# Biases written into PSUM banks, three places for expert weights, and another order of projections in a four-layer gated transformer

**Profile.** One profiled execution on the slowest core, in us unless ns is written; L12 is line 12 of the kernel. 1 busy time (PEld: TensorE's weight loads), 2 busy tenths in 40 slices (PEclk: granted clock), 3 DMA queues, 4 the chain that ended last, 5 costly groups with the idle time before them and its releaser, 6 DMA issues.

```text
span 1808.2 us, 29321 instructions
## 1 busy us (share of the span) xinstructions
PE 1406.7 (78%) x9774; PEld 1011.9 (56%) x9800; DVE 1084.9 (60%) x2366; ACT 735.7 (41%) x1458; POOL 640.6 (35%) x681
## 2 busy tenths in 40 slices
PE   1599949997995497988996599647699864995876
PEld 1255549854553396878883355526588632554433
DVE  6366673356868443645526588683356564887797
ACT  2155644424883132332321178413244222882432
POOL 4463340015610315654305474013833351732000
PEclk9999969996998698999998799967899985998988
DMA  8997120079924103322114997112452496950001
GB/s 269 227 158 90 20 82 1 1 238 167 128 34 154 53 24 117 119 99 78 34 55 150 245 121 94 56 62 61 115 156 87 140 177 158 117 73 1 0 12 36
DMA packets 142797, 181.23 MB, mean 100 GB/s; under 512 B 21632, under 2 KB 110592, under 8 KB 142656
## 3 DMA queue, kind: packets, MB, share of 16 engines
q0 software_dynamic: 77472, 94.96, 30.6%
q1 hardware_dynamic: 65216, 84.81, 14.4%
HBM read 120.96 MB, written 50.07 MB: 95 GB/s over the span
## 4 chain that ended last, share of the span: by engine, by line
PE 54%; DVE 15%; another core or an unknown queue 8%; DMA 7%; issue 6%; POOL 4%; ACT 4%; SPq 1%; DVEq 0%; POOLq 0%; ACTq 0%
PE PS L878 6%; PE PS L818 6%; PE PS L853 3%; PE PS L1051 3%; PE PS L1049 3%; PE PS L1050 3%; DVE nm L1731 3%; PE PS L1027 2%; PE PS L1026 2%; PE PS L1028 2%; PE PS L1037 2%; DMA stack<-mt 2%; PE PS L828 2%; DMA stack<-qk_parts 2%
## 5 line engine op out<-in xcount | busy, mean ns | idle before, releaser
L1731 DVE TENSOR_REDUCE nm<-PS 128x2 f32<-128x512 f32 x512 | 336.2, 681 | 136.0 <-PE PS L818 60.6
L818 PE MATMUL PS<-stack 48*128 48x256 f32 x1024 | 142.6, 360 | 81.1 <-DVE nm L1731 39.7
L818 PEld LDWEIGHTS PS<-stack 48*128 48x128 f32 x1024 | 86.0, 207 | 167.7 <-DVE nm L1731 87.6
L558 POOL DMA_DIRECT2D stack<-mt x128 | 71.3, 557 | 300.4 <-ACT mt L1317 298.3
L1308 ACT ACTIVATE probs<-PS 128x512 f32<-128x512 f32 x256 | 139.0, 594 | 57.6 <-PE PS L861 32.2
L1308 ACT ACTIVATE xng<-PS 128x512 f32<-128x512 f32 x256 | 139.0, 595 | 47.6 <-PE PS L861 27.3
L1408 ACT ACTIVATE hh<-PS 128x512 fp32r<-128x512 f32 x117 | 65.9, 597 | 190.7 <-PE PS L1037 153.4
L1403 ACT ACTIVATE hn<-PS 128x512 f32<-128x512 f32 x117 | 70.1, 600 | 168.6 <-PE PS L1028 136.7
L654 POOL TENSOR_TENSOR whi<-wslot,zero 128x4096 fp32r<-128x4096 f32 (+1 forms) x12 | 63.6, 5303 | 206.3 <-PE PS L1051 204.8
L1049 PE MATMUL PS<-whi,hh 128*128 x468 | 134.7, 288 | 0.0
L1050 PE MATMUL PS<-whi,hl 128*128 x468 | 134.7, 288 | 0.0
(11 more groups left out here) (293 smaller groups left out, 3357.0 us busy)
## 6 DMA issues: line engine op xcount, KB each, us to landing
stack<-qk_parts POOLq DMA_DIRECT2D x128, 256.0 KB, 4.2
qk_parts<-stack SPq DMA_DIRECT2D x32, 512.0 KB
qk_parts<-q_parts SPq DMA_DIRECT2D x32, 512.0 KB, 9.2
stack<-qk_parts POOLq DMA_DIRECT2D x128, 128.0 KB, 3.8
wslot<-W_dram POOLq DMA_DIRECT2D x16, 1024.0 KB, 7.8
ys_sorted<-yo SPq DMA_DIRECT2D x78, 128.0 KB
wide<-ctxT_dram SPq DMA_DIRECT2D x16, 512.0 KB, 7.3
wslot<-W_dram POOLq DMA_DIRECT2D x16, 512.0 KB, 5.1
```

The lines of the kernel that those rows point to most:

```text
L818: mm = pe.matmul(PS[:, (2 * t + h) % 3, qt * S:(qt + 1) * S], q[rows, qt * P:(qt + 1) * P], kk[rows], start=(l > 0 or qt == 0), stop=(l > ...
L1731: nc.vector.tensor_reduce(nm[:, j % 2, at:at + 2], PS[:, (2 * t + h) % 3, :].rearrange("p (q n) -> p q n", q=2), AX.X, ALU.max, negate=Tru ...
```

**Starting point.**

| what | value |
|---|---|
| median of 3 runs | 1799.63 us (1799.36 to 1800.49) |
| the profiled execution | 1809.97 us, span 1808.2 us |
| TensorE busy, share of the span | 1406.7 us, 78% |
| VectorE | 1084.9 us, 60% |
| ScalarE | 735.7 us, 41% |
| GpSimd | 640.6 us, 35% |
| expert tiles of layer 1, about | 617 to 945 us from the span's start |
| from there to the first scores of layer 2's attention | 945 to 1030 us |
| expert tiles of layer 2, about | 1240 to 1422 us |
| from there to the first scores of layer 3's attention | 1422 to 1518 us |

**Task.**

```python
x = x + tanh(g_xattn[l]) * xattn_l(layernorm(x), ctx)   # l = 0..3, 16 heads of 16
x = x + tanh(g_ffn[l])   * ffn_l(layernorm(x))
# xattn: softmax(q k^T / 4) v, then Wo; layers 1 and 3 have biases on q, k, v
# ffn_1, ffn_2: the two best experts e of a token, weighted by a softmax:
h = gelu(x @ W1[e] + b1[e])
y = h @ W2[e] + b2[e]
# ffn_3: weights rounded to -1, 0, 1 after division by mean(abs(W))
```

**Modification.**

- Biases: they are stored in 128 equal rows for each expert. ScalarE writes b1 into the PSUM bank ahead of the first product of a tile and VectorE writes b2 ahead of the second; the products add to what lies there. The hidden banks alternate between two pairs. A few products ahead of the stage fill the banks once.
- Weights: three places instead of two for the split weights; from the third expert on, the raw weights land in the place of the low part. The load of expert e waits for the end of expert e-3.
- The gathers after the experts wait for the stores of tiles that hold rows, by a count in a table, and no longer for all 39.
- Layers 2 and 3: another order of the projections; V copies (layer 1 too) and the norm ahead of the queries go from VectorE to ScalarE. The bias of V is added after the attention.
- Layer 3: its feed-forward weights are loaded after three quarters of the residual adds, ahead of the stores of the last two groups of queries, and their sums stand between the queries of groups 1 and 2.

```diff
+        def place(e):
+            return (e + 1) % 3
+        def w_hi(e):
+            return weights[:, place(e), 0]
+        def w_lo(e):
+            return weights[:, place(e), 1]
+        def w_raw(e):
+            return wslot[:, e] if e < 2 else w_lo(e).bitcast(F32)
...
+            def load_ternary():
+                sp.wait_ge(y_done[2], 24)
+                sp.dma_start(wslot[:, 0, 0:2048].rearrange("p (c h) -> p c h", c=KC),
+                             io["W1_3"].rearrange("(c p) h -> p c h", p=P)).then_inc(w0_in, 16)
+                sp.dma_start(wslot[:, 1, 0:2048].rearrange("p (j d) -> p j d", d=D),
+                             io["W2_3"].rearrange("(j p) d -> p j d", p=P)).then_inc(w0_in, 16)
...
-                if l == 3:
-                    sp.wait_ge(y_done[2], FED[2])
-                    sp.dma_start(wslot[:, 0, 0:2048].rearrange("p (c h) -> p c h", c=KC),
-                                 io["W1_3"].rearrange("(c p) h -> p c h", p=P)).then_inc(w0_in, 16)
-                    sp.dma_start(wslot[:, 1, 0:2048].rearrange("p (j d) -> p j d", d=D),
-                                 io["W2_3"].rearrange("(j p) d -> p j d", p=P)).then_inc(w0_in, 16)
...
+                    def load_biases(e):
+                        nc.gpsimd.dma_start(biases(l, e), io[f"b_{l}"][e * P:(e + 1) * P, :]).then_inc(bias_in, 16)
                     def split(e):
                         slot = e % 2
-                        w, wh, wl = wslot[:, slot, 0:n], whi[:, slot, 0:n], wlo[:, slot, 0:n]
-                        pool.wait_ge(tiles_done, pool.value_load(upto_e[0:1, e - 2:e - 1], min_val=1, max_val=2 * NT + 2))
+                        w, wh, wl = w_raw(e)[:, 0:n], w_hi(e)[:, 0:n], w_lo(e)[:, 0:n]
                         pool.wait_ge(w_in[slot], 32 * (EXPERTS // 2 * (l - 1) + e // 2 + 1))
                         nc.gpsimd.tensor_tensor(wh, w, zero[:].broadcast_to([P, n]), ALU.add).then_inc(split_hi, 1)
                         pool.wait_ge(split_hi, SPLITS * (l - 1) + 2 * CUTS + e - 1)
+                        pool.wait_ge(bias_in, 16 * (EXPERTS * (l - 1) + e + 1))
                         nc.gpsimd.tensor_tensor(wl, w, wh.bitcast(F32), ALU.subtract).then_inc(split_done, 1)
-                    def reload(e):
-                        if e + 2 < EXPERTS:
-                            pool.wait_ge(split_done, EXPERTS * (l - 1) + e + 1)
-                            load_expert(l, e + 2)
+                    def fetch(e):
+                        if e == 2:
+                            pool.wait_ge(split_done, EXPERTS * (l - 1) + 2)
+                        else:
+                            pool.wait_ge(tiles_done, pool.value_load(upto_e[0:1, e - 3:e - 2], min_val=1, max_val=2 * NT + 2))
+                            nc.gpsimd.tensor_tensor(gone[:, 0:1], zero[:], zero[:], ALU.add)
+                        load_expert(l, e)
+                        if e > 2:
+                            load_biases(e)
...
+                    pool.wait_ge(xo_done[l], B)
                     for e in range(2):
-                        reload(e)
+                        load_biases(e)
+                    fetch(2)
                     pool.wait_ge(xt_out, 16 * GROUPS * l)
                     pool.wait_ge(idx_done, 2 * l - 1)
                     for i in range(AHEAD):
...
                    pool.wait_ge(tables, l)
+                    pool.wait_ge(bias_in, 16 * (EXPERTS * (l - 1) + 2))
+                    load_biases(2)
                     for e in range(2, EXPERTS):
+                        if e > 2:
+                            fetch(e)
+                        if e == 3:
+                            gather_late(2)
                         split(e)
-                        if e < 4:
-                            gather_late(e - 1)
-                        reload(e)
+                        if e == 2:
+                            gather_late(1)
                     pool.wait_ge(split_done, EXPERTS * l)
                     pool.wait_ge(placed, l)
-                    pool.wait_ge(ys_out[0], 16 * ((NT + 1) // 2) * l)
-                    pool.wait_ge(ys_out[1], 16 * (NT // 2) * l)
+                    for p in range(2):
+                        pool.wait_ge(ys_out[p], pool.value_load(stored_e[0:1, p:p + 1], min_val=64, max_val=16 * (NT + 1)))
+                        nc.gpsimd.tensor_tensor(gone[:, p:p + 1], zero[:], zero[:], ALU.add)
...
                 else:
+                    u = 2 * l
                     keys_values(l, 0)
                     keys_values(l, 1)
-                    for g in range(GROUPS):
-                        if g + 2 < GROUPS:
-                            keys_values(l, g + 2)
-                        transposes(2 * l, g)
-                        queries(l, g)
+                    keys_values(l, 2)
+                    transposes(u, 0)
+                    keys_values(l, 3)
+                    queries(l, 0)
+                    transposes(u, 1)
+                    transposes(u, 2)
+                    queries(l, 1)
+                    queries(l, 2)
+                    transposes(u, 3)
...
                 def b(i, q, off):
                     p = q % 2
                     pe.wait_ge(xl_done, n0 + i + 1)
-                    pe.wait_ge(e_done, n0 + i + 1)
                     for h in range(nh):
-                        if not (isinstance(i, int) and n0 + i == 0):
-                            pe.wait_ge(gelu_done, h0 + nh * i - nh + h + 1 if not (isinstance(i, int) and i == 0) else h0)
-                        pe.matmul(PS[:, 1 + h, :], of_e[:, q, :], b1s[:, h * 512:(h + 1) * 512], start=True, stop=False)
+                        pe.wait_ge(pre_done, h0 + nh * i + h + 1)
                         for c in range(KC):
                             w = ds(off + (c * nj * P + h * 512), 512)
-                            pe.matmul(PS[:, 1 + h, :], xh[:, p, c, :], hi[:, w], start=False, stop=False)
-                            pe.matmul(PS[:, 1 + h, :], xl[:, p, c, :], hi[:, w], start=False, stop=False)
-                            mm = pe.matmul(PS[:, 1 + h, :], xh[:, p, c, :], lo[:, w], start=False, stop=(c == KC - 1))
+                            add = lambda x, w: pe.matmul(PS[:, hid_bank(p) + h, :], x[:, p, c, :], w, start=False, stop=True, skip_group_check=True)
+                            add(xh, hi[:, w])
+                            add(xl, hi[:, w])
+                            mm = add(xh, lo[:, w])
                         mm.then_inc(hid_mm, 1)
...
                def e(i, q, off):
                     pe.wait_ge(hl_done, h0 + nh * i + nh)
-                    if not (isinstance(i, int) and n0 + i == 0):
-                        pe.wait_ge(yo_done, n0 + i)
+                    pe.wait_ge(e_done, n0 + i + 1)
                     o = PS[:, 5, 0:D]
-                    pe.matmul(o, of_e[:, q, :], b2t[:], start=True, stop=False)
+                    add = lambda x, w: pe.matmul(o, x, w, start=False, stop=True, skip_group_check=True)
                     for j in range(nj):
                         w = ds(off + (KC * nj * P + j * D), D)
-                        pe.matmul(o, hh[:, j, :], hi[:, w], start=False, stop=False)
-                        pe.matmul(o, hl[:, j, :], hi[:, w], start=False, stop=False)
-                        mm = pe.matmul(o, hh[:, j, :], lo[:, w], start=False, stop=(j == nj - 1))
+                        add(hh[:, j, :], hi[:, w])
+                        add(hl[:, j, :], hi[:, w])
+                        mm = add(hh[:, j, :], lo[:, w])
                     mm.then_inc(tiles_done, 1)
...
+                for bank in (1, 2, 5):
+                    pe.matmul(PS[:, bank, :], in_row[:, 0, :], in_row[:, 0:4, :].rearrange("p j n -> p (j n)"), start=True, stop=True)
...
+                pe.wait_ge(idx_done, 2 * l)
+                for bank in (6, 7):
+                    for half in range(2):
+                        mm = pe.matmul(PS[:, bank, half * 256:half * 256 + 256], xh[:, 0, 0, :],
+                                       xh[:, 0].rearrange("p c t -> p (c t)"), start=(half == 0), stop=True,
+                                       skip_group_check=True)
+                mm.then_inc(pos_mm, 1)
...
+            def values(l, g):
+                act.wait_ge(v_mm, GROUPS * (l - 1) + g + 1)
+                for t in range(2):
+                    ins = nc.scalar.activation(v_heads(4 * g + 2 * t, 2)[:, :, :, 0:DH],
+                                               PS[:, 4 + t, :].rearrange("p (t h d) -> p t h d", t=2, d=DH), ACT.Identity)
+                ins.then_inc(v_done, 1)
+            def normed(u, g):
+                act.wait_ge(ln_v[u], 8 * g + 8)
+                if g >= 2:
+                    act.wait_ge(xT_mm, GROUPS * u + g - 1)
+                for t in range(4):
+                    at = 4 * g + t
+                    ins = nc.scalar.activation(xn_slot(u, g)[:, t, :], x_res[:, at, :], ACT.Identity,
```

(170 more changed lines are left out.)

108 lines of the change are left out of this document (49 added, 59 removed).

**Effect.** The edit saved 1.7% of the run time.

The changed kernel took 1773.99 us (median of 10 runs, 1759.05 to 1781.02); the kernel before, run beside it, took 1802.6 us (10 runs, 1796.68 to 1815.57). The ratio is 0.9828, with a 95% interval from 0.9795 to 0.9862: faster by 1.7%, about 31 us (28.6 us between the two medians). The forecast was 1715 us.

The account below looks back on a forecast made before the run. TensorE was taken as the limit in the expert stages of layers 1 and 2. Savings of 37 + 8 + 20 + 8 + 12 = 85 us led from 1799.6 to 1715 us, range 1670 to 1760 us.

Parts of the forecast that it names:

- Bias products, 37 us over both expert layers: Expert stages, layers 1 and 2: taking one-hot products off TensorE saves 28 us (117 wide) plus 9 us (78 half-wide).
- have room beside TensorE: Expert stages, layers 1 and 2: ScalarE and VectorE can write the biases beside TensorE; part of the 37 us.
- The rival that the forecast priced at 1.5 us a tile: Expert tiles: bias-write handovers cost 1.5 us in each of 78, 117 us, time about 1832 us; chance of slower 0.04.
- Third place for weights, 8 us: Where experts change: a load and its split begin an expert earlier, saving 8 us.
- the two gaps read as changes of expert: Layer 1's experts: two 20 us slices with 12.71 and 11.30 us of TensorE work, taken as loss at expert changes.
- Gathers from the filled tiles on, and the new order: 14 us in each of two layers: After each expert stage: gathers no longer wait for unfilled tiles, 20 us; reordered projections, 8 us; both over two layers.
- Last weights hidden, 12 us: Ahead of layer 3's attention: 10.42 us of waiting and a 2.27 us sum mostly hide, saving 12 us.
- Loaded earlier: Ahead of layer 3's attention: an earlier load of the last weights hides their wait and sum, 12 us.

Follow-up runs that it names:

- six variants: The changed kernel with: products back on TensorE; ScalarE's bias write moved; VectorE's layer 2 bias copy omitted; both; last weights earlier; that plus plain copies: 1739.4 to 1803.6 us.

**Why the forecast of 1715 us missed.**

The main cause of what was measured: the one-hot bias products left TensorE, and, with the cost of the writes that replaced them taken off, that paid in layer 1's experts alone. With as many columns put back on TensorE the kernel took 0.9978 of the time of before (0.9951 to 1.0005) against 0.9828 without them, and layer 1's expert stage grew by 20.6 us. The forecast counted 85 us; some 31 came. Its term for the products failed in layer 2, its term for the last weights had the wrong sign, and gathers moved or left in place held up the engines.

- **Bias products, 37 us over both expert layers: half right.** The step that failed is that ScalarE and VectorE "have room beside TensorE". That is true of layer 1, where a tile takes 6.7 us: the 23 us counted for it answer to the 20.6 us that the products cost when put back. In layer 2 a tile takes about 4.2 us, and the bias writes sit in the chain from one product to the next. Over 24 steady tiles the change gained 0.8 us there instead of 8.6 us. Putting the products back cost 4.4 us, and taking both writes off the handovers (one moved, one left out) gained 3.2 us. So the writes took back most of what the products gave, and the products gave half of their price; why no more is open. The rival that the forecast priced at 1.5 us a tile was the right mechanism in layer 2, at about a tenth of that price.
- **Third place for weights, 8 us: the sum fits by luck, the reading does not.** Of the two gaps read as changes of expert, one (18 us of idle time on ScalarE and VectorE) fell on a run of indirect gathers and not on an expert change; a tile distance of 22.7 us there before came back as 21.8 us between two other tiles. The other, behind a wait for GpSimd's split, is gone. With the products put back, 24 tiles of layer 1 still took 177.6 us against 192.9 before. In the trace of before, VectorE's cast that made the one-hot matrix took about 4.76 and 6.55 us instead of 0.23 at five of GpSimd's six pairs of splits in this stage (the sixth is the gap that is gone), and TensorE then waited for the next tile's tokens: tiles of 9.1 us instead of 7.3. The change removed that cast. How the 15 us divide between cast and third place was not tried apart; as an estimate from the tile distances of before, four tiles of 9.1 us among the 24 make some 7 us and the gap that is gone (16.5 and 9.6 us for two tiles) some 11.
- **Gathers from the filled tiles on, and the new order: 14 us in each of two layers, reached in one stretch of one trace.** Behind layer 1's experts the stretch fell by 15.1 us, but by only 8.6 to 10.2 us in six variants of the changed kernel that left that part as it was. Behind layer 2's it fell by 3.0 us, together with the next term. The step that failed is that gathers issued early cost nothing where they run. The first eight were issued ahead of the last tile's end, as forecast, and ScalarE stood still for 5.1 us among them: the last two tiles of layer 2 took 4.7 us longer than before, which is all that its stage grew by. The other 24 gathers run without a break, and while they run TensorE's counts are held back: ScalarE's third V copy stood still for 18.6 us. With plain copies in place of these gathers, which add the rows of other tokens (and with the last weights issued early in both kernels), the stretch lost 17.0 us, the last two tiles 4.4 us, and the ratio to the kernel before went from 0.9698 to 0.9647; what of that came from quicker copies was not told apart. Behind layer 1's experts the six variants ran their 24 gathers in one row too, and a copy of ScalarE stood still there for 10.2 to 17.3 us; in the changed kernel's own trace the row broke into 16 and 8, and the longest such wait was 7.7 us.
- **Last weights hidden, 12 us: wrong sign.** "Loaded earlier" was read from the place in the program and not from the queue. SyncE issues in order, so the loads stood behind the stores of two groups of queries, went out at 1452 us, landed 20.6 us later, and their sums now held up the last two groups of queries. Issued ahead of the last store of keys, at 1419 us, they no longer stood on the chain: the kernel took 1753.9 us, 20 us less.
- **Not forecast at all:** the first scores of layer 1 come 4.1 to 8.1 us later in all seven traces with the change. Two to three us of it stand already at layer 0's first scores, the rest where layer 1's V copies went to ScalarE, ahead of the queries. This was read from the traces and not tried.

**What to carry to other kernels.**

Work taken off the busiest engine is worth its columns only where the chain from product to product is shorter than the products; look at the tightest stage, tile by tile, and at what stands ahead of each result on the engine that receives the moved work. A load is as early as its place in its issuing queue, not in the program: ask what stands ahead of it there and when that can go. Work issued earlier runs beside something else; ask what it holds up there. Where an engine waits for something that had ended long ago, look at what GpSimd is issuing.

**What the runs showed of the hardware that was not expected.**

- While GpSimd issued indirect gathers back to back (about one in 1.25 us), counts from TensorE's matmuls arrived up to 20 us after the matmuls' ends, in a burst 3.5 us behind the last gather; five recorded counts of VectorE's came 2.3 to 3.5 us late towards the end of the same run. With plain copies, issued by GpSimd as well, they came within 0.02 us. Between 424 and 1480 us every idle time of ScalarE over 5 us without a known releaser, 11 in the kernel before and 14 in the changed one, ends inside a run of indirect gathers or within 4.5 us of its end (the longest in each expert stage is the wait for its first gathered tokens, which says nothing either way). That the gathers cause it was shown, by leaving them out, behind layer 2's experts and at the end of their stage; why they hold back the counts stays open. Of the rival, a fetch of instructions, the Trainium skill ("Runtime: NRT & Kernel Launch", "Instruction fetch mechanics") says that a taken branch out of the loaded window stalls its engine; here ScalarE's trace has no branch between 1412.05 and 1430.62 us, and the late counts themselves account for the stall.
- VectorE's cast waited out GpSimd's element-wise work. The timeline of the kernel before, VectorE and GpSimd:

```profile
873.98 4.76 DVE L2008 CAST of_e<-is_e 128x128 fp32r x1
...
881.30 6.53 DVE L2008 CAST of_e<-is_e 128x128 fp32r x1
...
871.64 7.01 POOL L654 TENSOR_TENSOR whi<-wslot,zero 128x4096 fp32r<-128x4096 f32 x1 [29.26 <-PE PS L1051]
878.74 9.01 POOL L656 TENSOR_TENSOR wlo<-wslot,whi 128x4096 fp32r<-128x4096 f32 x1
```

The casts end at 878.74 and 887.83 us, within 0.1 us of the ends of the two GpSimd instructions, and so do all 20 casts of the run that took over 0.5 us; alone, a cast takes 0.23 us. The Trainium skill ("SBUF — State Buffer", "SBUF: two separate sides") says that a GpSimd operation and a VectorE operation in a two-port mode, or with two SBUF inputs, share a pair of ports as an exclusive lock for a whole instruction, and the trace agrees in that each cast waited for the end of one. VectorE's new bias copy into PSUM overlapped such splits in 22 tiles and took 0.43 us in all 78.
